# Score slots in PSUM in an edge-attention stage: three per tile by chunk, changed to two in rotation

## What was changed

`slots` becomes two slots of 1024 columns (four PSUM banks instead of six), and the chunks take them in turn: chunk number n = 3t + c uses slot n mod 2, which is `(NC * u + c) % 2`, u being the parity of the tile. A chunk waits for the mask of the chunk two before it, and, where that chunk was copied out, for its copy.

```diff
-        slots = s.ps("slots", [P, NC, CHUNK])
+        slots = s.ps("slots", [P, 2, CHUNK])
...
             def scores(m, u, c, band):
                 t, (lo, width) = 2 * m + u, CHUNKS[c]
-                n, slot = NC * t + c, c
-                if not is_tile(m, u, 0):
-                    pe.wait_ge(slot_free, n - NC + 1)
-                    if band < c or (band == 1 and c == 1):
-
-                        pe.wait_ge(raw_copied, copies(t, band) - (1 if band == 0 and c == 1 else 0))
+                n, slot = NC * t + c, (NC * u + c) % 2
+                if not (isinstance(n, int) and n < 2):
+                    pe.wait_ge(slot_free, n - 1)
+                if c == 0 and band < 2 and not is_tile(m, u, 0):
+
+                    pe.wait_ge(raw_copied, 2 * t - 1 if band == 0 else 2 * CT - 1)
+                if c == 1 and not is_tile(m, u, 0):
+                    pe.wait_ge(raw_copied, copies(t, band))
...
                     nc.scalar.activation(raw[:, lo - CHUNK:lo - CHUNK + width],
-                                         slots[:, c, 0:width], ACT.Copy).then_inc(raw_copied, 1)
+                                         slots[:, (NC * u + c) % 2, 0:width], ACT.Copy).then_inc(raw_copied, 1)
...
                 nc.vector.tensor_tensor_reduce(
-                    out=sc[:, u, lo:lo + width], in0=slots[:, c, 0:width],
+                    out=sc[:, u, lo:lo + width], in0=slots[:, (NC * u + c) % 2, 0:width],
```

## The program it belongs to

```python
def _L2_gnn_ref(x, adj, weight, bias, node_w, edge_w):
    node_att = jax.nn.softmax(x @ node_w, axis=0)
    h = x @ edge_w
    e = h @ h.T
    e = jnp.where(adj > 0, e, NEG_BIG)
    edge_att = jax.nn.softmax(e, axis=1)
    combined_att = node_att * edge_att
    support = x @ weight
    output = adj * combined_att @ support
    return output + bias
...
x = _layernorm(x + _L2_gnn_ref(x, adj, ...), axis=-1)
```

## Where the time went without the edit

| | |
|---|---|
| time, median of 3 runs | 2561.92 us (2559.73 to 2562.93) |
| profiled execution, its own time | 2562.93 us |
| its span | 2561.2 us |
| mean granted clock of TensorE | 0.982 |
| busy: PE, DVE, ACT, POOL | 95%, 60%, 53%, 44% |
| the changed stage, first to last score matmul | 1722.0 to 2222.7 us of the span |

### Profiler output for the unedited kernel

One profiled execution on the slowest core, in us unless ns is written; L12 is line 12 of the kernel. 1 busy time (PEld: TensorE's weight loads), 2 busy tenths in 40 slices (PEclk: granted clock), 3 DMA queues, 4 the chain that ended last, 5 costly groups with the idle time before them and its releaser, 6 DMA issues. The chain is left out here.

```text
span 2561.2 us, 67408 instructions
## 1 busy us (share of the span) xinstructions
PE 2444.0 (95%) x25068; PEld 1564.0 (61%) x25068; DVE 1543.9 (60%) x3013; ACT 1358.5 (53%) x2024; POOL 1134.9 (44%) x970
## 2 busy tenths in 40 slices
PE   7997999999999999999789997999999999979998
PEld 6885777777777777777544443764444445534443
DVE  4336898898888888889532223555445556633222
ACT  3335888888888888888532222324333434323221
POOL 0005898888888888888501232001111111210223
PEclk9998999999999999999999998999999999989999
DMA  3216999999999999999644654216547668733664
GB/s 128 65 62 133 188 194 175 190 196 179 191 190 181 188 188 181 191 186 185 107 144 136 209 202 151 80 37 156 166 137 182 179 178 234 164 128 99 214 211 139
DMA packets 777879, 412.56 MB, mean 161 GB/s; under 512 B 690656, under 2 KB 711904, under 8 KB 769248
## 3 DMA queue, kind: packets, MB, share of 16 engines
q1 hardware_dynamic: 777696, 409.82, 69.7%
HBM read 201.15 MB, written 38.44 MB: 94 GB/s over the span
## 5 line engine op out<-in xcount | busy, mean ns | idle before, releaser
L805 DVE CUSTOM_DVE_ANT_0 att_scores<-att_slots,att_adj 128x1024 f32<-128x1024 f32 x528 | 575.8, 1091 | 41.9 <-POOL att_part_low L626 14.9
L626 POOL TENSOR_TENSOR att_part_low<-att_scores,att_part_high 128x1024 f16<-128x1024 f32 x352 | 574.8, 1651 | 12.0 <-ACT att_part_high L789 1.1
L750 ACT ACTIVATE att_scores<-att_scores,att_nmax 128x1024 f32<-128x1024 f32 x528 | 552.4, 1047 | 28.3 <-DVE att_lifted L816 26.1
L671 PE MATMUL att_slots<-l_kk,att_q 128*128 128x512 f16 x2112 | 466.9, 356 | 15.1 <-DMA att_q<-q_rows 9.1
L1333 PE MATMUL a_ps<-l_y,a_adj 128*128 128x512 f16 x1936 | 422.1, 381 | 9.0 <-DVE a_adj L1347 4.7
L824 DVE TENSOR_TENSOR att_near_low<-att_ps_t,att_near_high 128x512 f16<-128x512 f32 x528 | 316.3, 599 | 38.0 <-ACT att_near_high L759 36.8
L759 ACT ACTIVATE att_near_high<-att_ps_t 128x512 f16<-128x512 f32 x528 | 258.2, 523 | 150.5 <-PE att_ps_t L681 137.7
L1333 PEld LDWEIGHTS a_ps<-l_y,a_adj 128*128 128x128 f16 x1936 | 190.2, 98 | 240.8 <-DVE a_adj L1347 5.2
L671 PEld LDWEIGHTS att_slots<-l_kk,att_q 128*128 128x128 f16 x2112 | 195.1, 98 | 173.4 <-DVE att_least L805 24.9
L1079 PE MATMUL edge_ps_o<-l_sup,edge_pt_high 128*128 128x512 f16 x968 | 287.9, 379 | 0.0
L1318 ACT ACTIVATE a_adj<-l_adj 128x2816 f16<-128x2816 f32 x44 | 112.0, 2549 | 292.4 <-DMA l_adj<-in_adj_cols 271.5
(11 more groups left out here) (151 smaller groups left out, 3848.9 us busy)
## 6 DMA issues: line engine op xcount, KB each, us to landing
l_adj<-in_adj_cols SPq DMA_DIRECT2D x44, 1408.0 KB, 6.2
l_adj_tiles<-in_adj SPq DMA_DIRECT2D x22, 1354.0 KB, 6.1
att_adj<-in_adj SPq DMA_DIRECT2D x66, 384.0 KB, 4.3
p_x_in<-x SPq DMA_DIRECT2D x66, 256.0 KB, 2.6
att_q<-q_rows SPq DMA_DIRECT2D x44, 256.0 KB, 4.0
a_xres<-x SPq DMA_DIRECT2D x44, 256.0 KB, 2.9
scores_rows<-edge_raw SPq DMA_DIRECT2D x8, 842.0 KB, 3.5
p_x_in<-in_x SPq DMA_DIRECT2D x22, 256.0 KB, 2.6
```

The source lines that it names most:

```text
L626: nc.gpsimd.tensor_tensor(out=part[1][:, v, lo:lo + width], in0=sc[:, v, lo:lo + width], in1=part[0][:, v, lo:lo + width], op=ALU.subtract ...
L671: mm = nc.tensor.matmul(slots[:, slot, z:z + w], q[:, u, h % 2, a, h // 2, :], kk[:, h, lo + z:lo + z + w], start=a == 0, stop=a == 1)
L750: nc.scalar.activation(sc[:, v, lo:lo + width], sc[:, v, lo:lo + width], ACT.Exp, bias=nmax[:, v:v + 1], scale=-1.0).then_inc(exp_done, 1)
L805: nc.vector.tensor_tensor_reduce(out=sc[:, v, lo:lo + width], in0=slots[:, (NC * h + c) % 2, 0:width], in1=adj[:, u, lo:lo + width], scale ...
```

## Timing with the edit

The kernel now needs 0.73% more time.

| | before | after |
|---|---|---|
| time, median | 2560.82 us (2558.53 to 2562.93) | 2580.13 us (2577.53 to 2582.84) |
| ratio, 95% interval | | 1.0073 (1.0052 to 1.0092): slower by 18.7 us |
| span of the profiled execution | 2561.2 us | 2581.1 us |
| first to last score matmul (start to start) | 500.7 us (1722.0 to 2222.7) | 518.7 us (1723.7 to 2242.4) |

The 18.7 us are the ratio times the median before; the medians themselves lie 19.3 us apart. The range after is that of four executions; a fifth took 12857.42 us, was not profiled, and is left out of range and ratio, and why it was slow stays open.

What follows compares the result with a forecast made beforehand. The prediction took TensorE to bound the stage, with no later wait to swallow a delay; 10.8 us in band 2 plus 5.6 us in tile 1 made 16.4 us, to 2578.3 us, range 2573 to 2583.

Steps and rivals of the forecast that it cites:

- TensorE bounds the stage, so waits there reach the end: Score stage: TensorE waits only once, 1.7 us, so any new wait there goes straight onto the end.
- No other part of the change costs: First and second chunks: they wait for masks and copies of the tile before, done while TensorE ran products; no work added.
- Bands 0 and 1 (tiles 0 to 15) are free but for tile 1: Third chunks there: the first mask ends before they start, in band 1 about 3.5 against 1.0 + 5.2 us; no wait.
- Band 2: six waits, 10.8 us with restarts: Third chunks of six tiles: waits of 1.4 to 1.9 us for the first mask, about 0.1 us restart each; 10.8 us.
- Tile 1: 5.6 us: Third chunk of tile 1: first mask ends at 1751.8, chunk would start about 1746.2; 5.6 us, shifting the products behind it.
- the 16.4 us of the sum: Whole stage: 10.8 us for band 2 plus 5.6 us for tile 1, giving 2578.3 us.
- The other side: Band 2's third chunk modelled too early, or hidden waits take the delay back: time stays about 2562 us; same 0.04.

## Looking back

### Why the prediction was right, and where a term was too small

The change makes the kernel slower by 0.73% (interval 0.52% to 0.92%; medians 2580.13 us against 2560.82), since the third chunk of scores now shares its PSUM slot with the first chunk of its own tile and so waits for VectorE's mask of it. TensorE, which bounds the stage, then stands still in seven places: in tile 1, and in the six tiles 16 to 21 (band 2), whose first two chunks are only turned from stored rows. Adding only that wait to the kernel before, with its three slots kept, gave the same ratio, 1.0073.

1. *TensorE bounds the stage, so waits there reach the end.* Right. Before, it waited once, for 1.7 us that ended with the first score, so not at all between the first and the last. After, it waits 15.3 us more, and the stretch from first to last score grew by 18.0 us, from 500.7 to 518.7. That nothing takes the delay back later was read from waits in this stage alone, which say nothing of the next; it held there too, with 338.5 us from the last score to the end of the span before and 338.7 after.

2. *No other part of the change costs.* Right. The first two chunks have new waits too, for masks and copies of the tile before, and TensorE never stood on one of them. The reason given, that these are done while TensorE runs the products, does not hold in tile 1, which has no products ahead of it: there the copy that the first chunk now waits for ended only some 0.4 us before the chunk began (an estimate from the rows of the timeline), so that step was also lucky. The buffer with two banks less did not slow the masks, 1098 ns on average before and after, and with three slots kept the cost of the wait was the same. On this the Trainium skill, PSUM — Partial Sum Buffer, section "PSUM bank collisions raise a hardware error", says that the hardware does not arbitrate or stall when two engines meet in the same partitions of a bank, but raises an error. No run here shows such a meeting: with two slots as with three, the waits keep TensorE out of a slot until its mask and copy are done.

3. *Bands 0 and 1 (tiles 0 to 15) are free but for tile 1, since the second chunk is a computed one.* Right, with no other wait in either. A computed chunk of 1024 columns keeps TensorE busy for some 5.2 us, and the first mask ends meanwhile.

4. *Band 2: six waits, 10.8 us with restarts.* Right in sum, 10.9 us measured. The forecast took for each tile the time from the start of the third chunk to the end of the first mask in the trace before: 1.9, 1.7, 1.9, 1.7, 1.6, 1.4 us. The waits came out as 1.84, 1.65, 1.90, 1.65, 1.51 and 1.33 us, and each pause took about 0.17 us besides (9.4 us over five tiles against 8.55 of waits), where 0.1 had been assumed without a row that shows it. The rows before say what the 0.17 us are: tile 18's turns begin at 2159.60 and last 1.91 us, its third chunk begins at 2161.34, so the two overlap by 0.17 us, and a pause takes this overlap away. Keeping a third slot in band 2 alone brought the ratio from 1.0073 down to 1.0032. The reason named, that the mask stands behind the finish of an earlier tile, was right as well: with the mask moved ahead of the finish, in the kernel as changed, the waits were 0.59 to 0.65 us and the kernel took 2574.44 us. That finish waits for products which TensorE ends right ahead of the turns, so the delay is a round trip over VectorE that begins anew in every tile of the band.

5. *Tile 1: 5.6 us, because its mask stands behind all of tile 0 on VectorE.* The mechanism of the wait was right, but the term was too small, as it left out what the idle time does to the work behind it. The third chunk began 5.6 us late (5.44 of idle time and the lost overlap), but tile 1 cost 7.2. VectorE was busy for 5.26 of the 5.40 us of the wait, with the rest of tile 0 and then the mask; no run moved that work. In the idle time the granted clock fell from 1.00 to 0.50, that is from 2.4 to 1.2 GHz, and the third chunk behind it took 5.24 us instead of 3.53. That makes up the 1.6 us between the 16.4 us of the sum and the 18.0 of the stage. It was shown by giving TensorE 24 matmuls to do during the wait: in the one execution of it the chunk started as late as ever and took 3.53 us at a clock of 1.00, and the stretch was 517.1 us. In three other kernels with the same wait the chunk took 6.22 to 6.28 us and tile 1 cost 8.2 to 8.4, so 7.2 is the low end. The Trainium skill, TensorE: Matmul & The Clock Gate, section "What's actually happening", puts it so: "the default state is throttled, and activity releases the throttle." By that rule an idle stretch is priced with the slow work behind it, and the trace agrees in tile 1; the pauses of 1.3 to 1.9 us in band 2 left the clock at 1.00. With a third slot for tile 1's third chunk alone, the stretch was 511.6 us: 7.1 us less than as changed.

6. *The other side, that modelled matmul times put the third chunk too early, or that waits which the trace hides take it back.* It did not come. The measured waits stand within 0.2 us of those read from the modelled times.

The time, 2580.13 us, lies 1.8 us above the forecast of 2578.3 and inside its range. Part of that closeness is luck: the forecast started from a median before of 2561.92 us, later 2560.82 with one more execution, and the cost itself was 18.7 us by the ratio where 16.4 had been summed up. The two parts are additive: the stretch fell by 9.9 us with a third slot in band 2 alone and by 7.1 with one in tile 1 alone, 17.0 in sum, of the 18.0 that the change cost; the missing 1.0 is the slow chunk, which was that much longer in the first of these runs (6.22 us against 5.24).

### What to carry to other kernels

With fewer buffers than the steps of one round, look for the wait that now points into the same round: it costs wherever the steps between are short, here the two turned chunks of under 2 us, and nothing, once the pipeline runs, where they are long, here 5.2 us. The trace before prices it, tile by tile, as the end of the releasing instruction minus the start of the waiting one; look at the first rounds of the pipeline by themselves, where the releasing engine runs late. For a long wait of TensorE add what the work behind it costs at the lower clock, and where a releasing instruction stands behind work that nobody is waiting for, moving it ahead in its engine's queue is worth trying; here it took the changed kernel from 2580.13 to 2574.44 us.

### What the runs showed of the hardware

- The price of the lower clock varied. After an idle time of 5.44 to 5.61 us, the chunk that takes 3.53 us at a clock of 1.00 took 5.24, 6.22, 6.24 and 6.28 us in the profiled executions of four kernels, so 1.7 to 2.75 us more; what decides it is not shown. In the fence below, of the run with only the wait added, the clock is at 0.50 for the first 3 us and still at 0.58 on average in the next 3, while in the changed kernel it was back at 1.00 by 4.2 us behind the start of the chunk:

```profile
1748.00:1751.00 3.00, 3.00 (x11) 1.49 (x12) 1.07 (x2) 1.02 (x1) 0.00 (x0) 0.50 0.93 176
1751.00:1754.00 3.00, 3.00 (x14) 1.53 (x13) 0.00 (x0) 0.00 (x0) 0.00 (x0) 0.58 0.86 350
```

- The 24 added matmuls of 512 columns took 5.34 us, the last of them about 0.38, which leaves (5.34 - 0.38) / 23 = 0.216 us from one to the next. The Trainium skill, TensorE: Matmul & The Clock Gate, section "Back-to-back issue gap", gives N / 2.4 + 2.5 ns for an isolated matmul at the full clock, 215.8 ns for 512 columns, and about 131 ns for a sustained stream of them with their weight loads. These 24 were such a stream, and the trace has 216 ns: it agrees with the first figure and not with the second.
